# Receptance layers of an eight-layer hybrid kernel: the token-shift mix folded into weight matrices, and LayerNorm scaling on ScalarE

## The diff under test

W_r and W_k are each stored twice, scaled along the input channels by mu and by 1-mu. x and shifted x are multiplied by these apart and added in PSUM, so `r_old` and `r_mix` are gone. The normalisation is done on ScalarE as scale and bias, the bias (minus mean times rstd) being a small VectorE operation. The order of the work on each engine and the distances of the pipeline are changed too. The experts layers already did their normalisation so and only call the new helpers.

```diff
+    def shift(self, dve, g, u, done):
+        e.nc.vector.scalar_tensor_tensor(out=e.ln_shift[:, u, :], in0=e.ln_mv[:, u, :, 0], scalar=-1.0, in1=e.ln_rstd[:, u, :], op0=ALU.mult, op1=ALU.mult).then_inc(done, 1)
+    def normalise_act(self, act, b, g, u, shifted, shift_count):
+        act.wait_ge(shifted, shift_count)
+        after(act, self.xT_ps_done, g - 1)
+        for j in range(J):
+            x = e.nc.scalar.activation(e.xn[:, u, j, :], e.x_res[:, bass.ds(b * J + j, 1), :].rearrange("p a d -> p (a d)"), ACT.Identity,
+                                       bias=e.ln_shift[:, u, j:j + 1], scale=e.ln_rstd[:, u, j:j + 1])
...
 pe of receptance
+                if live(s + 1):
+                    n.wait_xT(eng, g + 2)
+                    after(eng, r_done, g)
+                    after(eng, relu_done, g)
+                    now, old = xT[:, v1, 1:1 + T], xT[:, v1, 0:T]
+                    nc.tensor.matmul(bank[K_BANK + v1][:, 0:T], wT[:, W_RK, :], now, start=True, stop=False)
+                    nc.tensor.matmul(bank[K_BANK + v1][:, 0:T], wT[:, W_RKO, :], old, start=False, stop=True)
+                    for j in range(J):
+                        part = bank[R_BANK + v1][:, j * P:(j + 1) * P]
+                        nc.tensor.matmul(part, token_cols(now, j), wT[:, W_RR, :], start=True, stop=False)
+                        m = nc.tensor.matmul(part, token_cols(old, j), wT[:, W_RRO, :], start=False, stop=True)
+                    m.then_inc(rk_ps, 1)
+                if live(s + 3):
+                    n.transpose(eng, g + 3, v1, bank[T_BANK], 0)
                 if live(s):
                     eng.wait_ge(k_done, g + 1)
                     after(eng, g_done, g - 1)
                     for j in range(J):
                         m = nc.tensor.matmul(bank[V_BANK + u][:, j * P:(j + 1) * P], token_cols(e.r_k[:, u, :], j), wT[:, W_RV, :], start=True, stop=True)
                     m.then_inc(v_ps, 1)
-                if live(s + 4):
-                    n.transpose(eng, g + 4, u, bank[T_BANK], 0)
-                if live(s + 2):
-                    eng.wait_ge(mix_done, g + 3)
-                    nc.tensor.matmul(bank[K_BANK + u][:, 0:T], wT[:, W_RK, :], e.r_mix[:, u, 1, :], start=True, stop=True)
-                    for j in range(J):
-                        m = nc.tensor.matmul(bank[R_BANK + u][:, j * P:(j + 1) * P], token_cols(e.r_mix[:, u, 0, :], j), wT[:, W_RR, :], start=True, stop=True)
-                    m.then_inc(rk_ps, 1)
...
 act of receptance
-                if live(s + 4):
-                    n.evacuate(eng, g + 4, u, bank[T_BANK], 0, mix_done, g + 3)
 (relu and tanh now for batch s + 1, not s + 2)
-                    for i in range(2):
-                        a = nc.scalar.activation(e.r_old[:, u, i, :], xT[:, u, 0:T], ACT.Copy, scale=e.bias_col[:, C_NMUR + i:C_NMUR + i + 1])
-                    a.then_inc(old_done, 1)
+                if live(s + 3):
+                    n.evacuate(eng, g + 3, v1, bank[T_BANK], 0, rk_ps, g + 2)
+                if live(s + 5):
+                    n.normalise_act(eng, s + 5, g + 5, v1, shift_done, g + 6)
...
 dve of receptance
                 if live(s + 5):
-                    n.normalise(eng, s + 5, g + 5, v1)
+                    n.shift(eng, g + 5, v1, shift_done)
                 if live(s + 6):
                     n.moments(eng, g + 6, u)
-                if live(s + 3):
-                    eng.wait_ge(old_done, g + 4)
-                    after(eng, rk_ps, g + 2)
-                    for i in range(2):
-                        o = nc.vector.scalar_tensor_tensor(out=e.r_mix[:, v1, i, :], in0=xT[:, v1, 1:1 + T], scalar=e.bias_col[:, C_MUR + i:C_MUR + i + 1],
-                                                           in1=e.r_old[:, v1, i, :], op0=ALU.mult, op1=ALU.add)
-                    o.then_inc(mix_done, 1)
-                if live(s + 6):
-                    n.variance(eng, g + 6, u)
 (gate of batch s)
+                if live(s + 6):
+                    after(eng, n.xn_done, g + 5 + n.earlier)
+                    n.variance(eng, g + 6, u)
...
 pool of receptance: the square now for batch s + 1 and ahead of the power
...
 setup, dve
+        for i, (new, old) in enumerate(((W_RR, W_RRO), (W_RK, W_RKO))):
+            nc.vector.tensor_scalar(e.wT[:, old, :], e.wT[:, new, :], e.bias_col[:, C_NMUR + i:C_NMUR + i + 1], None, ALU.mult).then_inc(folded, 1)
+        eng.wait_ge(folded, 3)
+        for i, new in enumerate((W_RR, W_RK)):
+            o = nc.vector.tensor_scalar(e.wT[:, new, :], e.wT[:, new, :], bc[:, C_MUR + i:C_MUR + i + 1], None, ALU.mult)
```

More of the change, by code:

```diff
@@ L58 @@
 W_BQR, W_BKR = 35, 36
-N_WT = 37
+W_RRO, W_RKO = 37, 38
+N_WT = 39
 C_BQ, C_BK, C_AQ, C_AK, C_CQ, C_CK, C_MUR, C_MUK, C_LNG, C_LNB, C_BF, C_BI = 0, 1, 2, 3, 4, 5, 6, 7, 8, 12, 16, 17
@@ L201, in normalise @@
                                           e.ln_mv[:, u, j, 0:1], e.ln_rstd[:, u, j:j + 1], ALU.subtract, ALU.mult)
+        x.then_inc(self.xn_done, 1)
+    def shift(self, dve, g, u, done):
+        e = self.e
+        g = g + self.earlier
+        dve.wait_ge(self.rstd_done, g + 1)
+        after(dve, self.xn_done, g - 1)
+        e.nc.vector.scalar_tensor_tensor(out=e.ln_shift[:, u, :], in0=e.ln_mv[:, u, :, 0], scalar=-1.0, in1=e.ln_rstd[:, u, :], op0=ALU.mult, op1=ALU.mult).then_inc(done, 1)
+    def normalise_act(self, act, b, g, u, shifted, shift_count):
+        e = self.e
+        g = g + self.earlier
+        act.wait_ge(shifted, shift_count)
[3 more added lines that the diff above has]
+                                       bias=e.ln_shift[:, u, j:j + 1], scale=e.ln_rstd[:, u, j:j + 1])
         x.then_inc(self.xn_done, 1)
@@ L682, in body @@
                     if i == 0 and live(s + 3):
-                        v = (par + 3) % 2
-                        eng.wait_ge(shift_done, g + 4)
-                        after(eng, n.xT_ps_done, g + 3 + n.earlier - 1)
-                        for j in range(J):
-                            a = nc.scalar.activation(e.xn[:, v, j, :], e.x_res[:, bass.ds((s + 3) * J + j, 1), :].rearrange("p a d -> p (a d)"), ACT.Identity,
-                                                     bias=e.x_shift[:, v, j:j + 1], scale=e.ln_rstd[:, v, j:j + 1])
-                        a.then_inc(n.xn_done, 1)
+                        n.normalise_act(eng, s + 3, g + 3, (par + 3) % 2, shift_done, g + 4)
                     if i == 0 and live(s + 2):
@@ L781, in body @@
                     if i == 4 and live(s + 4):
-                        v = par % 2
-                        eng.wait_ge(n.rstd_done, g + 4 + n.earlier + 1)
-                        nc.vector.scalar_tensor_tensor(out=e.x_shift[:, v, :], in0=e.ln_mv[:, v, :, 0], scalar=-1.0, in1=e.ln_rstd[:, v, :], op0=ALU.mult, op1=ALU.mult).then_inc(shift_done, 1)
+                        n.shift(eng, g + 4, par % 2, shift_done)
                     if i == 4 and live(s + 3):
@@ L834, in receptance @@
     bank, wT, xT = e.bank, e.wT, e.xT
-    old_done = sem("r_old")
-    mix_done = sem("r_mix")
     rk_ps = sem("r_rk")
+    shift_done = sem("r_shift")
     r_done = sem("r_tanh")
@@ L855, in body @@
             def body(s, par):
-                u = par % 2
+                u, v1 = par % 2, (par + 1) % 2
                 g = s + base
+                if live(s + 1):
[12 more added lines that the diff above has]
+                    n.transpose(eng, g + 3, v1, bank[T_BANK], 0)
                 if live(s):
@@ L863, in body @@
                     m.then_inc(v_ps, 1)
-                if live(s + 4):
-                    n.transpose(eng, g + 4, u, bank[T_BANK], 0)
-                if live(s + 2):
-                    eng.wait_ge(mix_done, g + 3)
-                    after(eng, r_done, g + 1)
-                    after(eng, relu_done, g + 1)
-                    nc.tensor.matmul(bank[K_BANK + u][:, 0:T], wT[:, W_RK, :], e.r_mix[:, u, 1, :], start=True, stop=True)
-                    for j in range(J):
-                        m = nc.tensor.matmul(bank[R_BANK + u][:, j * P:(j + 1) * P], token_cols(e.r_mix[:, u, 0, :], j), wT[:, W_RR, :], start=True, stop=True)
-                    m.then_inc(rk_ps, 1)
             steps(eng, *PIPE, body)
@@ L880, in body @@
             def body(s, par):
-                u = par % 2
+                u, v1 = par % 2, (par + 1) % 2
                 g = s + base
-                if live(s + 4):
-                    n.evacuate(eng, g + 4, u, bank[T_BANK], 0, mix_done, g + 3)
[L885 to L893, removed]
-                    for i in range(2):
-                        a = nc.scalar.activation(e.r_old[:, u, i, :], xT[:, u, 0:T], ACT.Copy, scale=e.bias_col[:, C_NMUR + i:C_NMUR + i + 1])
-                    a.then_inc(old_done, 1)
+                if live(s + 1):
+                    eng.wait_ge(rk_ps, g + 2)
+                    after(eng, k_done, g)
```

(26 more changed lines are left out.)

## The program it belongs to

```python
x = x + ffn(layernorm(x))

def ffn(x):
    x_prev = concatenate([zeros((B, 1, C)), x[:, :-1, :]], axis=1)
    xr = mu_r * x + (1.0 - mu_r) * x_prev
    xk = mu_k * x + (1.0 - mu_k) * x_prev
    r = sigmoid(einsum('btc,dc->btd', xr, W_r))
    k_act = square(relu(einsum('btc,dc->btd', xk, W_k)))
    return r * einsum('btc,dc->btd', k_act, W_v)
```

## The kernel as it stood

| | before |
|---|---|
| median of 3 runs, us | 4066.25 |
| lowest and highest, us | 4047.16, 4076.68 |
| profiled execution, us | 4061.74 |
| its span, us | 4059.9 |
| TensorE matmul busy, us (share) | 3765.0 (93%) |
| VectorE busy, us (share) | 3040.9 (75%) |
| ScalarE busy, us (share) | 2195.2 (54%) |
| GpSimd busy, us (share) | 1542.1 (38%) |
| mean granted clock of TensorE | 0.94 |

### Profiler output for the unedited kernel

The page is one execution under the profiler, slowest core; times in us unless marked ns, Lnnn a source line. Parts: engine busy times, 40 slices in busy tenths (PEclk is TensorE's granted clock), DMA queues, the critical chain, the costliest instruction groups (busy, mean ns, idle before and its releaser), DMA issues.

```text
span 4059.9 us, 93768 instructions
## 1 busy us (share of the span) xinstructions
PE 3765.0 (93%) x27888; PEld 2500.8 (62%) x27888; DVE 3040.9 (75%) x7991; ACT 2195.2 (54%) x4713; POOL 1542.1 (38%) x2997
## 2 busy tenths in 40 slices
PE   6999999799997999998999799999759999999997
PEld 4777777699884565557888555555433444444435
DVE  3777777688876888756888688887657888888848
ACT  3666666333323666663333166666524777777775
POOL 2344344364444555424444344443341112211105
PEclk8999999799997999988999799999976999999999
DMA  4111111122214444421122344444011111111101
GB/s 127 53 42 52 52 42 53 43 84 80 77 65 94 96 91 92 91 51 74 74 83 83 75 98 91 94 95 82 1 37 33 29 32 34 31 31 34 34 3 42
DMA packets 129906, 251.05 MB, mean 62 GB/s; under 512 B 25332, under 2 KB 105116, under 8 KB 105500
## 3 DMA queue, kind: packets, MB, share of 16 engines
q1 hardware_dynamic: 125380, 245.77, 23.1%
q10 hardware_dynamic: 4288, 2.24, 0.2%
HBM read 208.75 MB, written 39.19 MB: 61 GB/s over the span
## 4 chain that ended last, share of the span: by engine, by line
PE 56%; DMA 11%; DVE 4%; issue 4%; POOL 3%; SPq 1%; ACT 1%; DVEq 0%; POOLq 0%; ACTq 0%
PE bank L623 13%; PE bank L1110 11%; PE bank L1095 9%; DMA bounce_m<-arena 7%; PE bank L1078 7%; PE bank L634 6%; PE bank L1081 3%; DMA arena<-bounce_m 2%; PE bank L1155 2%; DVE arena L1275 1%; PE bank L1174 1%; DMA bounce<-arena 1%; SPq L1393 1%; PE bank L1143 1%; POOL ln_rstd L192 1%
## 5 line engine op out<-in xcount | busy, mean ns | idle before, releaser
L1205 ACT ACTIVATE arena<-bank 128x512 f32<-128x512 f32 x2048 | 1156.9, 596 | 633.5 <-PE bank L1095 606.0
L1277 DVE TENSOR_REDUCE arena<-bank 128x2 f32<-128x512 f32 x1024 | 682.9, 681 | 240.5 <-PE bank L1081 223.9
L1095 PE MATMUL bank<-arena 75*128 75x256 bf16 x4096 | 807.7, 280 | 37.4 <-DMA arena<-bounce_m 32.7
L1275 DVE TENSOR_REDUCE arena<-bank 128x1 f32<-128x512 f32 x1024 | 666.5, 685 | 176.5 <-PE bank L1078 167.3
L1110 PE MATMUL bank<-arena 128*32 128x256 f32 x8192 | 673.3, 401 | 3.3 <-ACT arena L1213 2.8
L623 PE MATMUL bank<-arena,w 128*128 128x256 f32 x2304 | 566.1, 386 | 5.3 <-POOL arena L802 3.3
L1095 PEld LDWEIGHTS bank<-arena 75*128 75x128 bf16 x4096 | 394.7, 100 | 255.1 <-ACT arena L1205 49.6
L192 POOL TENSOR_TENSOR ln_rstd<-ln_var,neg_half 128x2 f32<-128x2 f32 x256 | 179.4, 701 | 914.7 <-DVE ln_var L187 912.1
L677 ACT ACTIVATE arena<-bank 128x512 f32<-128x512 f32 (+1 forms) x320 | 177.9, 556 | 561.7 <-PE bank L623 529.5
L623 PEld LDWEIGHTS bank<-arena,w 128*128 128x128 f32 x2304 | 415.4, 191 | 61.3 <-issue 5.9
L1081 PE MATMUL bank<-arena 72*128 72x256 bf16 x2048 | 417.0, 290 | 30.1 <-DMA arena<-bounce 24.4
(11 more groups left out here) (155 smaller groups left out, 5769.3 us busy)
## 6 DMA issues: line engine op xcount, KB each, us to landing
arena<-bounce_s SPq DMA_DIRECT2D x64, 1024.0 KB, 4.6
arena<-bounce SPq DMA_DIRECT2D x288, 192.0 KB
arena<-bounce SPq DMA_DIRECT2D x576, 64.0 KB
arena<-bounce_f SPq DMA_DIRECT2D x32, 1024.0 KB, 4.6
bounce<-arena SPq DMA_DIRECT2D x160, 192.0 KB, 2.1
x_res<-L_attn_a_x SPq DMA_DIRECT2D x4, 1024.0 KB, 9.6
out<-x_res SPq DMA_DIRECT2D x32, 128.0 KB, 1.7
bounce_m<-arena SPq DMA_DIRECT2D x96, 24.0 KB, 7.7
```

What stands on the lines that cost most here:

```text
L1095: x = nc.tensor.matmul(bank[ST + (h * UH + m) % 2][:, t * T:(t + 1) * T], kk, qs[0:STACK + M_ROWS, u4, h, :], start=True, stop=True)
L1205: nc.scalar.activation(weights[:, w0:w0 + 2, :].rearrange("p t q -> p (t q)"), bank[ST + (h * UH + m) % 2][:, :], ACT.Exp).then_inc(exp_do ...
L1275: o = nc.vector.tensor_reduce(e.a_max[:, u, h * J + m:h * J + m + 1], src[:, :], X, ALU.max)
L1277: o = nc.vector.tensor_reduce(e.a_max[:, u, h * J:(h + 1) * J], src[:, :].rearrange("p (t k) -> p t k", k=T), X, ALU.max)
```

## Forecast, written ahead of the run

The prediction took VectorE to bound the receptance layers before and TensorE after: 64 steps at 2.75 instead of 3.03 us give -18 us, plus about 2 us of setup, from 4066 us to 4050 us, range 4030 to 4078 us.

## Measured

The kernel now needs 1.1% less time.

| | before | after |
|---|---|---|
| median, us | 4073.43 (20 runs) | 4058.27 (20 runs) |
| lowest to highest, us | 4038.9 to 4123.79 | 3987.66 to 4087.52 |
| profiled execution, us (span) | 4061.74 (4059.9) | 4076.96 (4075.2) |
| its mean granted clock | 0.94 | 0.931 |
| ratio of the comparison | | 0.9892, 95% interval 0.9849 to 0.9935 |

The comparison counts only executions within 1.5% of the fastest of their kernel, and since one run of the new kernel took 3987.66 us this left 6 of its 20 against 16 of the old one's 20, so that 0.9892 overstates the gain. The further runs (0.9947 x 4076.01 us is 22 us less) are the better measure.

A forecast was written before the change was run, and what follows sets the result against it.

The forecast's parts named there:

- VectorE bounds the layer before, and losing the mixes and the normalisation frees it: Receptance layers: VectorE, busy 17.90 of 20 us, loses 0.84 and 0.97 us, leaving under 1.5 of 2.7 us a step.
- TensorE sets the end afterwards: Receptance layers: TensorE, with 18 matmul instructions a step instead of 12, sets the end.
- A step of 2.75 us: Receptance layers: a step takes 2.75 us instead of 3.03, from 2.5 to 2.65 us of matmuls plus waits.
- one or two small waits: TensorE in a receptance step: allowance on top of 2.5 to 2.65 us of instructions, giving 2.75 us.
- the step part: Both receptance layers: (2.75 - 3.03) x 64 steps, -18 us.
- The price of the stream: TensorE in a receptance step: fourteen 128-column instructions and four of 256 columns at 0.22 to 0.27 us, 2.5 to 2.65 us.
- Two microseconds of folding in the setup: Setup: the four folding operations add about 2 us.
- The time: Whole kernel: 4050 us, range 4030 to 4078 us, with a chance of 0.80 for within 1%.

The follow-up runs named there:

- The further runs: 10 further runs of the new kernel, unchanged, compared with the kernel before: ratio 0.9947, interval 0.9899 to 0.9996.

## Review

### Why the prediction was right and wrong

The main cause of the measured outcome: before the change VectorE was busy 17.90 of 20 us in the receptance layers, and in the rest it waited for the power on GpSimd. Two mixes, 0.84 us of each step of 3.03 us, were part of that work. Once they are folded into the weights, **and** the work is put in the new order, with TensorE's products ahead of its transposes, TensorE sets the step, and it takes 2.50 us. The layers shrink from 103.7 and 103.6 us to about 90 and 89 us, 28 us together. Both halves are needed. With the new order and normalisation but without the fold, the layers took 104.6 and 103.4 us, no gain, though there one mix also took 0.36 us longer beside GpSimd; with the fold but in the old order, 100.8 and 102.4 us; with the fold and the new order but normalisation left on VectorE, 89.6 and 89.3 us, nearly everything.

A run's time follows its mean granted clock: over 38 runs of the old kernel it falls by 36.3 us for every 0.01. Taken at equal mean clock in this way, the new kernel needs 23.1 us less than the old one (30 runs, 95% interval about 2.3 either way), 0.6%. The traces would make it more: 28 us less in the layers, 0.9 us more of setup, and about 1.5 us further from that line, because the removed time ran at full clock and its loss lowers the mean. That is 29 us, and the runs do not say where the other 6 us are.

Point by point:

- *VectorE bounds the layer before, and losing the mixes and the normalisation frees it.* Right for the mixes: VectorE was busy 17.90 of 20 us, and only the kernels without the mixes came below 103 us a layer. The forecast counted the normalisation as part of the relief, and that is not borne out: with the mixes gone it made 0.08 us a step at most, and moved alone, in the old order, it made a ring through ScalarE and TensorE, layers of 145 us and a kernel of 4145.03 us.
- *TensorE sets the end afterwards.* Right: it never waits in the new kernel, and with the six instructions for shifted x left out the step falls from 2.50 to 1.98 us. Its busy figure of 20.00 of 20 us would not show this alone, as the fold in the old order gave 19.86 at a step of 2.85 us.
- *A step of 2.75 us.* This is the step of the forecast that failed, a term of its sum with the wrong size: 2.50 us was measured. The forecast had 2.5 to 2.65 us for a dense stream, from a stretch where four instructions of 128 columns follow each other in 0.45 us, and added "one or two small waits". There are none: no TensorE instruction has idle time before it, and each follows the last at the dense rate. The error is 0.25 x 64 = 16 us, so the step part came to 34 us by this sum, not 18; by the layers' whole lengths, with filling and emptying of the pipeline, 28 us.
- *The price of the stream.* In the new kernel a 256-column float32 product, two instructions, takes 0.43 us from start to start, which is 4 x 256 columns at 2.4 GHz (0.427 us). "FP8 and Floating Point Precision" of the Trainium skill, section TensorE Precision Notes, counts four passes through the array for true FP32, and the trace agrees.
- *Two microseconds of folding in the setup.* Half of that: the four operations take 0.96 us of VectorE, and the first transposes start at 36.24 instead of 35.39 us.
- *Not in the sum: the order of the work.* The forecast treated the change as work moved between engines. Added up so, the fold in the old order should have reached about 2.5 us; it measured 2.85 us, since a buffer now stays in use until the last product and the next transpose waits behind its release. The order was in the diff and should have been followed ring by ring. The forecast never argued that the whole change has the order it needs; on this point it was right by luck.
- *The time.* 4050 us was forecast, within 1%. Against the median of the runs known then (4066.25 us) a true gain of 23 us makes 4043 us, inside the range of 4030 to 4078 us; the measured median, 4058.27 us, is inside too. The printed ratio of 0.9892 would mean 4022 us and lies below the range, a gain of 44 us; the 28 us by which the layers shrank do not bear that out, so it overstates the gain. The forecast of the gain, 16 us, was too small by 7 us on the measure at equal clock.

Still open are the 6 us between the layers and the times, and which part of the new order does it: the order on TensorE, ScalarE, VectorE and GpSimd and the distances of the pipeline were changed together, and the trace of the fold in the old order points to TensorE's and ScalarE's. Also open is why the low clock lasts differently from run to run. It is not the change alone: two traces of the same new kernel had 262 and 142 us of it at the start of the cross attention, and with it that layer took 1025.7 us in one and 972.1 us in the other.

### What to carry to other kernels

In this pipeline work moved off a full engine paid only where the fixed order on the others let the new packing happen. For each wait, follow the ring of buffer releases in program order, since a fold or a move can lengthen the life of a buffer (here `xT`) or put a producer behind its consumer's result (here the normalisation behind relu). When each run's time follows its mean granted clock, as here at 36 us per 0.01, compare layers in the traces or times at equal clock; ten runs of a kernel without any gain had a median 18 us lower. Once TensorE set the step here, its blocks of independent matmuls ran at the dense rate read in another stretch of the same trace, and the allowance for waits was the error; where a ring held them, in the old order, they did not.

### What the runs showed of the hardware

- **The half clock outlasts the idle time by far.** After the gap at the start of the cross attention TensorE stayed at 0.50, 1.2 GHz, until 138 to 262 us after the layer began, by the trace. In the longest of these it was busy 20.00 of 20 us in every window from 3060 to 3220 us, all at 0.50; the window from 3240 to 3260 us, with 19.77 us, was at 1.00. "TensorE: Matmul & The Clock Gate" of the Trainium skill, section What's actually happening, says that the throttled state is the default and that activity releases it. Here the clock stayed at 0.50 through 160 us of a fully busy TensorE, and the measurement decides.
- **A slow ring and a low clock came together.** With the normalisation moved alone, TensorE waited 1.6 to 1.8 us in the steps that were read. Near the start of the last layer's loop it was at 1.00, busy 5.30 of 10 us, and then the clock changed between the two levels to the end: the windows of 20 us from 4060 to 4120 us show 0.76, 0.59 and 0.72. A step took 3.65 us at 1.00 and up to 5.00 us later. In the old kernel, with a wait of 0.58 us a step and 14.96 of 20 us busy, the window from 4000 to 4020 us was at 1.00.
- **VectorE operations take longer beside GpSimd.** The same two mixes took 0.84 us before and 1.20 us in the kernel with the new order but without the fold. All of it is in the second: 0.47 us before, and 0.83 us there, where it runs beside the square on GpSimd; the first takes 0.45 us in both. The three traces that have these mixes hold 384 of them. Each of the 63 with 0.45 us or more of a GpSimd operation beside it took 0.75 to 0.91 us, and each of the 206 with none took 0.44 to 0.49 us. Mixes that began ahead of the GpSimd operation kept that time too. The normalisation is alike: its two operations took 0.97 us before, with the addition to `x_res` on GpSimd beside them, and 0.60 us in the fold in the old order, where GpSimd was idle. No run moved such an operation on purpose.
